# A new deal of a batch's work over its 16 units, with the denominators transposed right behind the scores

### What does this kernel compute?

```python
xn = layernorm(x)                                    # per row
q, k, v = xn @ WqT + bq, xn @ WkT + bk, xn @ WvT + bv    # 4 heads of 32
s = where(adj == 0, -10, clip(q @ k.T / sqrt(32), -10, 10))
g = softmax(s) @ v @ WoT + bo + xn                   # over all 1024 columns
x2 = x + layernorm(g) * gamma + beta
yn = layernorm(x2)
top2 of (yn @ Wg + bg); w = softmax(those two)
out = x2 + sum over the two experts e of w_e * (gelu(yn @ W1[e] + b1[e]) @ W2[e] + b2[e])
```

### Which lines change?

All five lists are dealt anew over the 16 units. In units 3, 7, 11 and 15, PE transposes the denominators between scores and context, and DVE inverts them between its two clips. The pieces have another order, with the gate in unit 0 of the batch after next, and q, k, k, q by halves in units 6, 7, 11, 12. The stacks are built by halves: 64 DMAs of 64 KB for a batch where there were 32 of 128 KB; PE waits for a half where it first needs it (units 0, 4, 8), and the parts' buffers alternate. `choose` is split (`find_top` in unit 1, the rest in unit 2). The statistics of the next batch but one's input are taken in units 12 and 15. The roots for the second half of g and the first half of y are one call (`gy`, unit 11). Six of a batch's 16 list entries move to units 0 to 2 of the following batch. The loops are gone: all 9 bodies are written out on every engine.

```diff
-PIECES = {0: ("cT", 0), 1: ("wo", 0), 2: ("xT", 0), 3: ("rank", 0), 4: ("xT", 1), 5: ("q", 0), 6: ("q", 1),
-          7: ("v", 0), 8: ("cT", 1), 9: ("wo", 1), 10: ("k", 0), 11: ("k", 1), 12: ("v", 1), 13: ("yT", 0),
-          14: ("yT", 1), 15: ("gate", 0)}
-LISTING = (5, 6, 7, 8, 9, 13, 14, 15)
+PIECES = {0: ("gate", 0), 1: ("cT", 0), 2: ("wo", 0), 3: ("rank", 0), 4: ("xT", 0), 5: ("xT", 1), 6: ("q", 0),
+          7: ("k", 0), 8: ("cT", 1), 9: ("wo", 1), 10: ("v", 0), 11: ("k", 1), 12: ("q", 1), 13: ("v", 1),
+          14: ("yT", 0), 15: ("yT", 1)}
+LISTING = {7: (0,), 8: (1, 2), 9: (3, 4), 10: (5, 6), 14: (7,), 15: (8, 9)}
+LATE_LISTING = {0: (10, 11), 1: (12, 13), 2: (14, 15)}
+QK_ORDER = ((0, 0), (1, 0), (1, 1), (0, 1))
...
SP
+            for b in range(B):
...
+                    for which, half in QK_ORDER[:3]:
+                        stack(sp, b + 1, which, half)
+                if b > 0:
                     sp.wait_ge(x2_ready, 2 * b)
                     load_res(b)
+                if b + 1 < B:
+                    stack(sp, b + 1, *QK_ORDER[3])
...
PE, scores and body
+                    for needed in {0: [(0, 0), (1, 0)], NC // 2: [(1, 1)], NC: [(0, 1)]}.get(u, []):
+                        pe.wait_ge(*stacked_by(b, *needed))
...
-                    pe.wait_ge(v_taken, 2 * b + 2)
...
+                    if s % GROUP == 3 and lagged(b, s, 7):
+                        transpose_den(before(b, s, 7)[0], before(b, s, 7)[1] // GROUP)
+                    if lagged(b, s, 2):
+                        if u == 0:
+                            pe.wait_ge(v_taken, 2 * bb + 2)
+                        context(bb, bb % 2, u)
                         denominators(bb, u)
-                    if s % GROUP == 3 and lagged(b, s, 7, first, tail):
-                        transpose_den(before(b, s, 7)[0], before(b, s, 7)[1] // GROUP)
...
ACT, take of q and k, and body
+                    act.wait_ge(*stacked_by(b - 1 + half, *QK_ORDER[(n + 2) % 4]))
...
+                    if s == 14 and b > 0:
+                        norm_of("y", b - 1, 1)
                         take_context(*before(b, s, 2))
                         probabilities(b, s, 0)
-                    if not first and s in (6, 14):
-                        norm_of_y(b - 1, 1 - par, s // 8)
                         probabilities(b, s, 1)
-                    if runs("xT", b, first, last, tail) and s in (1, 2):
-                        norm_of_x(b + 1, s - 1)
-                            if s == at + 1:
-                                norm_of_g(b - 1, 1 - par, half)
+                    if s in (1, 3) and b + 1 < B:
+                        norm_of_x(b + 1, s // 2)
+                    if s in (5, 11) and b > 0:
+                        norm_of("g", b - 1, int(s == 11))
+                    if s == 12 and b > 0:
+                        norm_of("y", b - 1, 0)
...
DVE, body
                         clip(b, s, 0)
+                    if s % GROUP == 3 and lagged(b, s, 7):
+                        invert(before(b, s, 7)[0], before(b, s, 7)[1] // GROUP)
...
+                    if s == 13 and b > 0:
+                        stats_of("y", b - 1, 1)
                         clip(b, s, 1)
-                    if s % GROUP == 3 and lagged(b, s, 7, first, tail):
-                        invert(before(b, s, 7)[0], before(b, s, 7)[1] // GROUP)
+                    if s in (12, 15) and b + 2 < B:
+                        stats_of_x(b + 2, int(s == 15))
+                    if s in (4, 10) and b > 0:
+                        stats_of("g", b - 1, int(s == 10))
+                    if s == 8 and b > 0:
+                        stats_of("y", b - 1, 0)
                         if s == 1:
+                            find_top(b - 2)
+                        if s == 2:
                             choose(b - 2)
+                        if s == 5:
+                            slots(b - 2, par)
+                        if s == 6:
                             entries(b - 2, par)
-                        if s == 4:
-                            slots(b - 2, par)
...
POOL, body
+                    if b + 1 < B and s == (1 if b == 0 else 0):
+                        rstd_of_x(b + 1)
+                    if s == 11 and b > 0:
+                        rstd_in("gy", b - 1)
...
+                        if s == 4:
+                            rstd_in("g0", b - 1)
+                        if s in (6, 12):
+                            second_norm(b - 1, (b - 1) % 2, int(s == 12))
+                        if s == 13:
+                            rstd_in("y1", b - 1)
+                    if b >= 3:
+                        for n in LATE_LISTING.get(s, ()):
+                            list_entries(b - 3, 1 - par, n)
```

More of the change, by code:

```diff
@@ L4 @@
+import itertools
 import math
@@ L192, in before, with lagged, bodies, runs @@
             return (b, s - lag) if s >= lag else (b - 1, s - lag + UNITS)
[L194 to L230, removed]
+        def lagged(b, s, lag):
+            return not (b == 0 and s < lag) and not (b == B and s >= lag)
+        def bodies(body):
+            for b in range(B + 1):
+                body(b, b % 2)
+        def runs(kind, b):
+            if kind in ("rank", "gate"):
+                return b >= 2
+            return b < B - 1 if kind in NEXT else b > 0
+        def of_batch(kind, b):
+            return b + 1 if kind in NEXT else b - 2 if kind in ("rank", "gate") else b - 1
+        def stacked_by(b, which, half):
+            if (which, half) == (1, 0):
+                return (first_keys, 64 * H) if b == 0 else (stacked[1, 0], 64 * H * b)
+            return stacked[which, half], 64 * H * (b + 1)
+        def qk_turn(b, which, half):
+            return 4 * b + QK_ORDER.index((which, half))
         def start_bank(kind, half):
@@ L289, in load_res @@
                 sp.dma_start(x_res[:, :, :], x_v[b]).then_inc(res_loaded, 16)
-            def stack_next(b, par):
-                parts = [p[:, :] for p in part]
-                for which in range(2):
-                    sp.wait_ge(qk_high, 4 * b + 2 * which + 2)
-                    sp.wait_ge(qk_low, 4 * b + 2 * which + 2)
-                    stack(sp, par, which, parts, slice(0, N), stacked[par] if which else q_copied)
             for half in range(2):
@@ L638, in _ @@
                 act.wait_ge(bias_ready, 1)
-                for which in range(2):
-                    first_take(which, half)
-            bodies(act, body)
+                for which, half_ in QK_ORDER[2 * half:2 * half + 2]:
+                    take_qk(0, which, half, start_bank("qk"[which], half))
+            bodies(body)
+            take("yT", 1, B - 1)
             gap_exp(B - 1)
@@ L797, in body @@
                         kind, half = PIECES[s - 1]
-                        if runs(kind, b, first, last, tail) and kind in ("v", "wo", "rank"):
-                            take(kind, half, b + 1 if kind in NEXT else b - 1, 1 - par)
-                    if s == 0 and has(b, 2):
-                        take("gate", 0, b - 2, par)
-                    if not first and s in (5, 13):
-                        stats_of_y(b - 1, 1 - par, s // 8)
-                    if not tail:
-                        clip(b, s, 1)
@@ L806, in body @@
-                    if s % GROUP == 3 and lagged(b, s, 7, first, tail):
-                        invert(before(b, s, 7)[0], before(b, s, 7)[1] // GROUP)
-                    if runs("xT", b, first, last, tail) and s == 0:
-                        stats_of_x(b + 1)
-                    if not first:
-                        for half, at in enumerate((2, 10)):
-                            if s == at:
-                                stats_of_g(b - 1, 1 - par, half)
-                    if has(b, 2):
+                        m = of_batch(kind, b)
```

433 lines of the change are left out of this document (202 added, 231 removed).

### What does the profiler show before the change?

One profiled execution on the slowest core, in us unless ns is written; L12 is line 12 of the kernel. 1 busy time (PEld: TensorE's weight loads), 2 busy tenths in 40 slices (PEclk: granted clock), 3 DMA queues, 4 the chain that ended last, 5 costly groups with the idle time before them and its releaser, 6 DMA issues. The chain is left out here.

```text
span 1004.0 us, 23312 instructions
## 1 busy us (share of the span) xinstructions
PE 856.5 (85%) x6326; PEld 561.1 (56%) x6326; DVE 734.7 (73%) x1901; ACT 639.5 (64%) x1298; POOL 612.1 (61%) x645
## 2 busy tenths in 40 slices
PE   4599999898898899789979889832499999899996
PEld 2244444344443444435435434421499999899996
DVE  4777887986987887697798698744376777566664
ACT  4487887777777687577677767621265656455653
POOL 4314654588578578558668847786654555455554
PEclk9699999999999999899999999955699999999999
DMA  9674034044124114304404401352544333333341
GB/s 276 157 149 108 22 85 105 22 125 120 31 85 122 52 50 125 99 30 117 130 1 124 129 2 40 94 171 74 141 113 128 106 105 92 89 108 107 95 111 30
DMA packets 83423, 97.14 MB, mean 97 GB/s; under 512 B 15167, under 2 KB 65994, under 8 KB 83296
## 3 DMA queue, kind: packets, MB, share of 16 engines
q1 hardware_dynamic: 71248, 70.62, 27.9%
q0 software_dynamic: 10176, 22.18, 6.9%
q10 hardware_dynamic: 1872, 2.82, 0.9%
HBM read 40.90 MB, written 25.98 MB: 67 GB/s over the span
## 5 line engine op out<-in xcount | busy, mean ns | idle before, releaser
L673 DVE SCALAR_TENSOR_TENSOR probs<-ps_s,cap 128x1024 f32<-128x1024 f32 x256 | 304.5, 1216 | 50.2 <-PE ps_s L436 47.7
L526 ACT ACTIVATE probs<-probs 128x1024 f32<-128x1024 f32 x256 | 262.6, 1052 | 57.1 <-DVE probs L673 56.0
L1194 ACT ACTIVATE hidT<-ps_h,b_now 128x128 f32<-128x128 f32 x568 | 161.9, 368 | 113.8 <-PE ps_h L1154 82.0
L436 PE MATMUL ps_s<-q_stack,k_stack 128*128 128x512 f32 x512 | 167.2, 443 | 28.5 <-DVE probs L673 14.8
L931 POOL TENSOR_TENSOR ctx_n<-ctx_n,prod 128x512 f32<-128x512 f32 x112 | 145.0, 1294 | 44.5 <-DVE prod L695 40.7
L1154 PE MATMUL ps_h<-xT,w_now 128*128 128x128 f32 x1136 | 152.6, 278 | 3.5 <-DVE xT L1213 3.5
L1164 PE MATMUL ps_y<-probs,hidT 128*128 x1136 | 151.6, 277 | 0.2 <-ACT hidT L1194 0.2
L1154 PEld LDWEIGHTS ps_h<-xT,w_now 128*128 128x128 f32 x1136 | 140.6, 195 | 3.7 <-DVE xT L1213 3.7
L455 PE MATMUL ps_d<-probs,place 128*32 128x512 f32 x1024 | 136.0, 603 | 7.1 <-ACT den_sb L538 7.1
L446 PE MATMUL ps_c<-probs,v_sb 128*32 128x512 f32 x1024 | 139.8, 619 | 0.0
L1164 PEld LDWEIGHTS ps_y<-probs,hidT 128*128 128x128 f32 x1136 | 138.5, 192 | 1.3 <-issue 0.6
(11 more groups left out here) (140 smaller groups left out, 1044.7 us busy)
## 6 DMA issues: line engine op xcount, KB each, us to landing
q_stack<-part SPq DMA_DIRECT2D x112, 128.0 KB
k_stack<-part SPq DMA_DIRECT2D x112, 128.0 KB
rows<-sorted_scratch SPq DMA_DIRECT2D x71, 129.0 KB
rows<-sorted_scratch SPq DMA_DIRECT2D x71, 65.0 KB
rows<-mid_scratch SPq DMA_DIRECT2D x71, 64.0 KB
x_res<-x_dram SPq DMA_DIRECT2D x8, 512.0 KB, 4.6
x_in<-x_dram SPq DMA_DIRECT2D x7, 512.0 KB, 4.2
probs<-adjT_dram ACTq DMA_DIRECT2D x4, 512.0 KB, 7.9
```

Of the source, the lines that this page charges most:

```text
L436: last = pe.matmul(ps_s[hp][:, n, :], k_stack[par][:, h, j * P:(j + 1) * P], q_stack[par][:, h, half * NQ:(half + 1) * NQ], start=True, st ...
L526: act.activation(buf, buf, ACT.Exp).then_inc(probs_ready, 1)
L673: dve.scalar_tensor_tensor(out=probs[:, u % RING, 2 * hp:2 * hp + 2, :], in0=ps_s[hp][:, :, :], scalar=-CLIP, in1=c, op0=ALU.max, op1=ALU. ...
L1194: act.activation(hidT[:, n % 2, m, :], ps_h[n % 2][m // 2][:, m % 2 * P:m % 2 * P + P], ACT.Gelu, bias=b1_now[:, n % 4, m:m + 1]).then_inc ...
```

### How long did it take before?

| | us |
|---|---|
| three runs | 1005.1, 1012.34, 1009.95; median 1009.95 |
| profiled execution | 1005.89, of which 1004.0 is the span |
| attention, batches 0 to 7 (34.1 to 638.9) | 604.8 |
| tail of the attention and hand-over (638.9 to 714.7) | 75.8 |
| experts (714.7 to 1004.0) | 289.3 |

### Faster or slower?

The edit saved 4.9% of the run time.

| | before | changed |
|---|---|---|
| median of 4 runs | 1010.01 us | **960.17 us** (957.48 to 962.41) |
| profiled execution, span | 1004.0 | 958.4 |

The changed kernel takes **0.9513 of the time before, 95% interval 0.9476 to 0.9550**. That is 50 us less, where 978 (28 less) was forecast with a range of 945 to 1001. It is nearest to the first rival, 955.

The account below looks back on a forecast made before the run. PE's work plus what PE waits for was taken to bound attention; five batches 4.9 us shorter (24.7), 2 in batches 0, 1 and 7, and 1.4 for the first clip, off 1005.9, gave 978 us, range 945 to 1001.

Parts of the forecast that it names:

- first rival: Steady batches: the five new PE waits do not come, as ACT may reach the copies early enough; 955 us, chance 0.22.
- What goes: Steady batch: PE waits on inverse, stacks, clips, v's second half and yT vanish, 6.3 us; half clock 1.6 and loop 0.8 also.
- the loop's turn: Where the loop turns back, PE stands 3.93 us on issue; writing it out saves 0.8 us a batch.
- The inverse's 0.97: PE's wait for DVE's inverse of the denominators, 0.97 us a batch, gone once made between two clips.
- What comes and what shrinks: Steady batch: new PE waits in units 6, 7, 11, 13, 14 add 4.6 us (0 to 6.7); shrinking waits save 0.8.
- Unit 3: The rest of `choose` delays unit 2's clips and DVE's scale, for which moved transposes wait: 1.2 us for 0.47 + 1.10.
- Unit 13: v's second half waits for ACT's take of q, behind another normalisation: 1.45 us (0 to 1.63).
- Batches 0, 1 and 7: These hold part of the steady batches' gain: 2 us less together, between 0 and 3 x 4.9.
- The tail: Taken as unchanged: POOL's six extra list entries fit its slack, or cost 7.6 us; growth over 3 us shows the forecast wrong.
- second rival: Inverse's wait moved, not removed; new waits at upper ends and lower clock returns: 997 us, chance 0.15.
- third rival: Unit 3: DVE's take of wo waits for POOL's late list entries, margin 1.85 us; 1019 us, chance 0.08.
- Stacks: SP's 64 stack DMAs a batch at 0.63 us each, 40 us, stay hidden; margin 6 us before ACT's write in unit 13.

### Why was the prediction half right?

The direction, the list of waits that would go, and the order of things in a steady batch held. The sum was off by 18 us, in four places: batches 2 to 6 took 20 less than forecast, batches 0, 1 and 7 five less, the start 1.5 less, and the tail 8 more.

- **What goes** held. All of the 6.3 us left PE's list in batch 3, though the k stack's 0.46 stood in that batch alone, and the loop's turn with the clock behind it is 6.7 by its own run. The clock stands at 1.00, which was worth at most 6.9 us and not 8.0: before, the granted clock is 0.50 or 0.51 in three stretches of batches 2 to 6 (3.4, 6.9 and 3.4 us, the second at the loop's turn), and the 8.0 came of the rounded mean 0.98. The inverse's 0.97 a batch agrees with the 0.7 to 1.6 that undoing it costs in batches 2, 3, 5 and 6; batch 4 carries the 1.34 of the list entry in the changed kernel and not in the other.
- **What comes and what shrinks was too large; this is the step that failed most.** The prediction left 0.95 + 1.2 and added 4.6, in all 6.75 us of waits a batch; 2.69 came: 0.81 (0.95 forecast) in unit 2, none (1.2) in unit 3, 1.19 (1.45) in unit 6, none (0.35) in 7, 0.25 (0.65) in 11, none (1.45) in 13, 0.44 (0.7) in 14. That is 4.06 less, but five times batch 3 is not the whole of the 20. Over batches 2 to 6 PE's idle time fell from 46.6 to 15.0 us, by 31.6 where the terms came to 16.5, and its busy time by 12.8 where they had the clock's 8.0. So 15.1 of the 20 lie in waits and 4.8 in busy time, which no run explains.
- Unit 3 failed on a price. I carried the 3.3 us of `choose` over from the earlier trace rows, where the comparisons took 1.45 beside POOL's sum. In the new deal POOL is issuing list entries there, and the pair takes 0.36. Putting the residual back beside it brought 0.64 of the wait back.
- Unit 13 failed on ACT's timing: it ends its take of q at 296.65, and PE begins v's second half at 296.70. The wait is just covered; the kernel with all entries listed early, which pushes ACT a little, shows it at 0.67. The bounds, 0 to 1.63, held it; the value taken did not. The first rival had the sum, in part by luck: of its five waits three came, 1.88 us of 4.6, and unit 3 and the busy time, which it did not name, made up for them. Its reason, that ACT and DVE arrive early, holds by a hair in unit 13 and not at all in units 2 and 6.
- **Batches 0, 1 and 7** gave 7.0 for the 2 taken, inside the bounds of 0 and 14.7.
- **The tail was not unchanged.** It grew by 8.0, beyond the 3 that the prediction gave as a sign of being wrong. The prediction said that POOL's slack there would hold the six entries, and named 7.6 us if not. Of the 5.47 that wo's take waited, 1.35 are POOL's, and 4.1 come of the expert weights sent off ahead of the entries, which the prediction did not name. That its 7.6 lies near the 8.0 is luck. About 4 of the 8 us are left with the weights moved; of these 1.35 is that wait, and the rest was not settled (the gate now stands in the tail's first units).
- **The second rival** did not come: in batches 2 to 6 the moved transposes wait for a scale in unit 11 alone, 0.25 us, and no half clock returned. Batch 7 shows its mechanism, with 0.53 in unit 7 and 1.13 in unit 11.
- **The third rival** did not decide in the steady batches, though its margin there is 0.1 at most and not 1.85: DVE gets to the take earlier than in my walk, since `choose` is shorter. It was not asked for the tail, where other transfers are under way.
- **Stacks** stayed covered, with a margin of 5.4 us for the 6 worked out, and the price by the DMA held.

### What carries over to other kernels?

A price read from a trace holds only beside the same neighbour: before carrying an instruction's time to its new place, look at what the other engines ran beside it, and at what will run beside it then. A small transfer on which an engine waits is priced with the large ones that will be under way when it starts, and the end of a kernel has other large ones than its middle. And an instruction that is moved away from one neighbour stands beside another: in the old order the residual's move freed `choose` and held up `entries`, and was worth nothing; in the new order, where it stands beside neither, putting it back cost 12 us, part of it through the list entries behind it.

### What had not been expected of the hardware

- DVE's two comparisons of 128x64 took 1.45 us beside a POOL sum and 0.36 without, and it was one of the two that took it all, ending just behind the sum (1.29 and 0.21). Instructions of 128x8 went from 0.12 and 0.18 to 1.20 and 1.24 beside POOL's residual and sum, one of them with a single tensor as input; searches of 128x8 kept their 0.16.
- DVE moved on 1.44 us after POOL's record of the last list entry ended when nothing was ahead of it, and 5.6 when two DMAs of 2 MB each had been sent off four us before its issue.
- A DMA's issue on SP costs 0.63 to 0.64 us for 128, 64 and 32 KB alike.
